# The s row of every block by way of a buffer in memory

## The edit

`s_hi`, `s_lo`, the eight products of each block and ScalarE's copy are gone. SyncE writes the block's four columns of `s_steep` to 512 floats in device memory, element by element, waits for that, and reads them back as one row spread over all 128 partitions. `set_s_steep(0)` moves ahead of VectorE's first dot product; the transfers of blocks 2 and 3 stand behind the output stores of blocks 0 and 1 in SyncE's order.

```diff
+        s_rows = nc.dram_tensor("s_rows", [N], F32, kind="Internal").ap()
...
         @block.sync
+            def spread_s(b):
+                row = s_rows[FIRST[b] * P:FIRST[b] * P + C]
+                sp.wait_ge(s_steep_ready, b + 1)
+                sp.dma_start(row.rearrange("(w p) -> p w", p=P),
+                             s_steep[:, FIRST[b]:FIRST[b] + W], allow_slow_non_contiguous=True).then_inc(s_written[b], 16)
+                if b >= 2:
+                    sp.wait_ge(score_ready, T * (b - 1))
+                sp.wait_ge(s_written[b], 16)
+                sp.dma_start(s_row[:, b % 2, :], row.rearrange("(a i) -> a i", a=1).partition_broadcast(P)) \
+                    .then_inc(s_row_ready[b], 16)
...
+            spread_s(0)
             sp.wait_ge(adj_loaded[0][G - 1], 16)
             sp.dma_start(w_src_b[:, :], ...)
+            spread_s(1)
-            for n in range(T):
...
+            for b in range(Q):
+                for n in range(FIRST[b], FIRST[b] + W):
...
+                if b + 2 < Q:
+                    spread_s(b + 2)
...
         @block.scalar
-            def take_s_row(b): ...
             high_part_of_h(1)
-            take_s_row(0)
             low_part_of_h(0)
...
                 if b + 1 < Q:
-                    if k == 4:
-                        take_s_row(b + 1)
...
         @block.vector
-                nc.vector.tensor_scalar(s_hi[:, tiles], dots[:, tiles, 1], STEEP, bias_steep[:, 0:1],
-                                        ALU.mult, ALU.add).then_inc(s_hi_ready, 1)
-            def set_s_lo(b): ...
...
                 if j == 0:
-                    dve.wait_ge(s_row_ready, b + 1)
+                    dve.wait_ge(s_row_ready[b], 16)
...
             for k in range(K):
                 norm_stats(k)
+            set_s_steep(0)
             sum_dot(8, 0)
...
             search(0, 2)
-            set_s_steep(0)
             sum_dot(12, 0)
-            set_s_lo(0)
...
         @block.tensor
-            def spread_s(b): ...
             def turn_best(b):
                 pe.wait_ge(folded, b + 1)
-                pe.wait_ge(s_row_ready, b + 1)
+                if b > 0:
+                    pe.wait_ge(gate_row_ready, b)
+                else:
+                    pe.wait_ge(spread_taken, 2)
...
             sum_h_lo(0)
-            spread_s(0)
...
-                    if j == SPREAD_S_AT[b + 1]:
-                        spread_s(b + 1)
```

More of the change, by code:

```diff
@@ L75, in gnn_layer @@
     GATES_AT = 5
-    SPREAD_S_AT = {1: 9, 2: 9, 3: 9}
     TURN_AT = {1: 11, 2: 10, 3: 10}
@@ L110, in gnn_layer @@
         s_steep = sb("s_steep", [P, T], F32)
-        s_hi = sb("s_hi", [P, T], F16)
-        s_lo = sb("s_lo", [P, T], F16)
+        s_rows = nc.dram_tensor("s_rows", [N], F32, kind="Internal").ap()
         mask = sb("mask", [P, SLOTS * T * C], F16)
@@ L178, in gnn_layer @@
         s_steep_ready = sem("s_steep_ready")
[L179 to L182, removed]
+        s_written = [sem(f"s_written{b}") for b in range(Q)]
+        s_row_ready = [sem(f"s_row_ready{b}") for b in range(Q)]
         diag_fixed = sem("diag_fixed")
@@ L294, in _ @@
                 sp.dma_start(x_sb[:, tiles, :], x_tiles[:, tiles, :]).then_inc(x_loaded[k], 16)
+            spread_s(0)
             sp.wait_ge(adj_loaded[0][G - 1], 16)
             sp.dma_start(w_src_b[:, :], w_src.rearrange("(a h) -> a h", a=1).partition_broadcast(P)).then_inc(w_src_loaded, 16)
-            for n in range(T):
-                sp.wait_ge(rest_added, n // W + 1)
-                sp.wait_ge(main_added, n + 1)
-                sp.dma_start(out_tiles[:, n, :], x_sb[:, n, :]).then_inc(stored, 16)
+            spread_s(1)
+            for b in range(Q):
+                for n in range(FIRST[b], FIRST[b] + W):
+                    sp.wait_ge(rest_added, b + 1)
+                    sp.wait_ge(main_added, n + 1)
+                    sp.dma_start(out_tiles[:, n, :], x_sb[:, n, :]).then_inc(stored, 16)
+                if b + 2 < Q:
+                    spread_s(b + 2)
             sp.wait_ge(stored, 16 * T)
@@ L409, in take_dots @@
                                      scale=1.0 / H_SCALE).then_inc(turned_dots_ready, 1)
[L411 to L416, removed]
             def take_gate_row(b):
@@ L766, in _ @@
                         set_s_steep(b + 1)
-                        set_s_lo(b + 1)
                     if k == FOLD_AT:
@@ L777, in _, with turn_best @@
         def _(pe):
-            def spread_s(b):
-                pe.wait_ge(s_lo_ready, b + 1)
+            def turn_best(b):
+                pe.wait_ge(folded, b + 1)
                 if b > 0:
```

## The program it belongs to

```python
h = jnp.maximum(_layernorm(x, axis=-1), 0.0)
s_src = jnp.einsum('bnh,h->bn', h, attn_w_src)
s_dst = jnp.einsum('bnh,h->bn', h, attn_w_dst)
scores = s_src[:, :, None] + s_dst[:, None, :] + attn_b[0]
scores = jax.nn.leaky_relu(scores, negative_slope=0.2)
scores = jnp.where(adj == 0, -jnp.inf, scores)
attn = jax.nn.softmax(scores, axis=-1)
out = x + jnp.einsum('bij,bjh->bih', attn, h)
```

## Baseline

| what | value |
|---|---|
| time, median of 3 runs | 225.81 us (225.67 to 226.0) |
| the profiled execution's own time | 226.51 us |
| its span on the slowest core | 224.7 us |
| TensorE products busy | 208.4 us (93%) |
| VectorE busy | 168.3 us (75%) |
| ScalarE busy | 138.6 us (62%) |
| software DMA queue (masks, gates, casts) | 44.1% of 16 engines |
| SyncE's DMA queue (x, w_src, out) | 12.4% of 16 engines |
| `w_src_b<-in_w_src`, a 2 KB row read to 128 partitions | 256.0 KB, lands after 5.7 us |
| chain that ended last | PE 81%, DVE 8%, ACT 3%, DMA 3%, issue 3% |

### Its profile

One profiled execution on the slowest core, in us unless ns is written; L12 is line 12 of the kernel. 1 busy time (PEld: TensorE's weight loads), 2 busy tenths in 40 slices (PEclk: granted clock), 3 DMA queues, 4 the chain that ended last, 5 costly groups with the idle time before them and its releaser, 6 DMA issues.

```text
span 224.7 us, 4508 instructions; the slowest of 8 cores (222.1 to 224.7 us)
## 1 busy us (share of the span) xinstructions
PE 208.4 (93%) x1729; PEld 122.7 (55%) x1729; DVE 168.3 (75%) x302; ACT 138.6 (62%) x206; POOL 38.4 (17%) x65
## 2 busy tenths in 40 slices
PE   1399998779999999999999999999999999999993
PEld 1099974335555555555555555555655555555551
DVE  0759994899999989999995589999638696552005
ACT  3196967678999666696975477799416275441000
POOL 2474960080000009100000510000006000000000
PEclk9999999999999999999999999999999999999999
DMA  6969999999991007989910297200006941000005
GB/s 119 290 253 191 141 187 228 186 174 197 187 172 23 1 3 98 169 142 197 211 32 3 41 165 170 93 3 0 0 3 94 173 138 67 3 0 3 0 0 187
DMA packets 14265, 24.41 MB, mean 109 GB/s; under 512 B 1059, under 2 KB 7971, under 8 KB 14244
## 3 DMA queue, kind: packets, MB, share of 16 engines
q0 software_dynamic: 9472, 15.47, 44.1%
q1 hardware_dynamic: 4624, 8.65, 12.4%
q10 hardware_dynamic: 148, 0.01, 0.0%
HBM read 21.24 MB, written 4.19 MB: 113 GB/s over the span
## 4 chain that ended last, share of the span: by engine, by line
PE 81%; DVE 8%; ACT 3%; DMA 3%; issue 3%; DVEq 0%; POOL 0%; ACTq 0%; POOLq 0%
PE acc L829 20%; PE acc L828 20%; PE acc L827 20%; PE acc L876 6%; PE acc L867 3%; PE acc_rest L840 3%; PE acc_rest L844 3%; DMA x_sb<-in_x 3%; PE acc_rest L842 3%; DVE score L642 2%; ACT open_d L396 1%; DVE prob_lo L649 1%; PE acc L889 1%; DVE best L570 1%; DVE stats L512 1%
## 5 line engine op out<-in xcount | busy, mean ns | idle before, releaser
L827 PE MATMUL acc<-h_hi,prob_hi 128*128 128x460 f16 x256 | 91.3, 357 | 1.1 <-DVE prob_lo L649 1.1
L829 PE MATMUL acc<-h_hi,prob_lo 128*128 128x460 f16 x256 | 91.4, 357 | 0.0
L828 PE MATMUL acc<-h_lo,prob_hi 128*128 128x460 f16 x256 | 91.4, 357 | 0.0
L436 ACT ACTIVATE prob<-score,dots 128x512 f32<-128x512 f32 x64 | 43.4, 715 | 21.3 <-DVE score L642 21.2
L656 DVE SCALAR_TENSOR_TENSOR prob_lo<-prob,prob_hi 128x1024 f16<-128x1024 f32 x30 | 36.7, 1223 | 11.8 <-ACT prob_hi L451 11.5
L451 ACT ACTIVATE prob_hi<-prob 128x1024 f16<-128x1024 f32 x30 | 31.7, 1057 | 16.8 <-PE acc L829 14.7
L829 PEld LDWEIGHTS acc<-h_hi,prob_lo 128*128 128x128 f16 x256 | 24.8, 97 | 25.0
L827 PEld LDWEIGHTS acc<-h_hi,prob_hi 128*128 128x128 f16 x256 | 24.7, 97 | 20.3 <-DVE prob_lo L649 1.6
L317 POOL DMA_DIRECT2D mask<-gate_row x11 | 14.4, 1795 | 121.5 <-ACT gate_row L425 121.5
L828 PEld LDWEIGHTS acc<-h_lo,prob_hi 128*128 128x128 f16 x256 | 24.8, 97 | 18.6
L642 DVE SCALAR_TENSOR_TENSOR score<-s_row,d_steep,mask 128x512 f32<-128x512 f32 x44 | 31.1, 749 | 0.0
(11 more groups left out here) (73 smaller groups left out, 203.5 us busy)
## 6 DMA issues: line engine op xcount, KB each, us to landing
mask<-in_adj POOLq DMA_DIRECT2D x16, 512.0 KB, 18.1
mask<-gate_row POOLq DMA_DIRECT2D x11, 512.0 KB, 8.8
x_sb<-in_x SPq DMA_DIRECT2D x8, 512.0 KB, 11.2
out<-x_sb SPq DMA_DIRECT2D x16, 256.0 KB, 3.0
h_hi<-h_full POOLq DMA_DIRECT2D x5, 256.0 KB, 11.4
w_src_b<-in_w_src SPq DMA_DIRECT2D x1, 256.0 KB, 5.7
score<-in_w_dst ACTq DMA_DIRECT2D x1, 2.0 KB
score<-in_b ACTq DMA_DIRECT2D x1, 0.0 KB
```

What stands on the lines that cost most here:

```text
L436: nc.scalar.activation(prob[:, q % 2, half, :], score[:, q % 2, half, :], ACT.Exp, bias=dots[:, j, 0:1]).then_inc(prob_ready, 1)
L827: nc.tensor.matmul(out_main, p_hi, hi[:, 0:MAIN], start=start, stop=False)
L828: nc.tensor.matmul(out_main, p_hi, lo[:, 0:MAIN], start=False, stop=False)
L829: last = nc.tensor.matmul(out_main, p_lo, hi[:, 0:MAIN], start=False, stop=stop)
```

## A guess before measuring

It took TensorE to bound the kernel from about 60 us, a ScalarE and VectorE chain before; 225.8 - 1.35 - 1.0 = 223.4 us, 8 times in 10 between 222.4 and 225.2.

## Measured

Run time went up by 15.2%.

The kernel after took 260.97 us (median of 4 runs, 258.96 to 263.87) against 225.91 us before: 1.152 times, with a 95% interval of 1.148 to 1.155. It is 35 us slower. The spans of the eight cores went from 222.1 to 224.7 us up to 251.9 to 259.5 us, so all cores lose.

What follows compares the result with a forecast made beforehand.

Steps and rivals of the forecast that it cites:

- The price of the write: Each block's element-wise write of 512 single floats: put at 3 us; with read and semaphores 9 to 11 us.
- a slack of 15.6 us: Block 2 before the change: column there at 110.97 us, first score starts at 126.56 us; the new path must fit.
- The price of the read: Reading the row back for all partitions: same shape as the w_src row, which landed after 5.7 us.
- Block 0: Startup: the new path for block 0 has over 20 us, with busy DMA engines.
- The way to a slower kernel: Write over 15 us misses the slack and TensorE's two pairs in hand at three block starts: some 2 us each, 229 us.
- The gains: Steady part 1.35 us and startup 1.0 us off 225.8 us, giving 223.4 us.
- the spreading products: Eight TensorE products per block, 0.45 us, removed for blocks 1 to 3 with nothing filling their place: 1.35 us.
- 1.0 us for the startup: ScalarE's copy of h's low part begins 1.3 us earlier without the row; most survives VectorE's wait: 1.0 us.
- VectorE's wait for the moved column: Startup: moved column calculation waits for the dots, estimated 1.3 us, less 0.3 us of small operations gone.

## Looking back

### Why the prediction was wrong

The main cause: the write puts 512 single floats side by side into a 2 KB stretch of memory, sixteen in every 64 bytes, and in this form it takes 7.5 to 25 us to land, while other transfers move slowly or not at all; with the read that has to wait for it, the row comes too late at every block's start. The kernel took 261.0 us in place of 225.9. The same 512 floats set 64 bytes apart, with the row read from elsewhere, landed after 1.9 to 4.5 us in blocks 1 to 3 and the kernel took 227.7 us; with the floats packed and the same row read from elsewhere it took 258.6 us; with the same 2 KB written as 128 pieces of 16 bytes, 223.2 us.

**The price of the write: the step that failed.** The prediction put the write at 3 us, with no row to rest on, and the whole new path (write, wait, read) at 9 to 11 us against a slack of 15.6 us, the time from a block's column to the first score that uses its row in the kernel before. The write took 7.5 us at the least and up to 19.3 us in blocks 1 to 3. The whole path took 22.5 us in block 1 of the slowest core (the write issued at 80.64 us, the row there at 103.17 us), and 19 to 26 us over all cores in blocks 1 to 3 (from the issue of the write to VectorE's first score). The slack was also read from block 2 alone, and block 1 has less. In the kernel before it is 12.6 us there, from the end of the column to the first score:

```profile
72.30 0.23 DVE L586 TENSOR_SCALAR s_steep<-dots,bias_steep 128x4 f32<-128x4 f32 x1
...
85.14 1.42 DVE L642 SCALAR_TENSOR_TENSOR score<-s_row,d_steep,gated 128x512 f32<-128x512 f32 x2
```

That would still have held 9 to 11 us. The Trainium skill, DMA: Bandwidth & Descriptors, section Specifications, names 512 bytes as the least piece for full rate and says that below it the DMA engines read, modify and write. Taken alone that rule makes all floats alike, packed or apart; in the measurements their place decided by 31 us (258.6 us packed, 227.7 us when 64 bytes apart). The size of a piece alone does not give the price; how closely the pieces lie counts too.

**The price of the read.** It was taken from a like transfer that landed after 5.7 us. Without the write it took 3.0 to 5.0 us in blocks 1 to 3, so this was on the safe side; with packed writes about, it took 4.3 to 15.3 us there. The prediction asked what each transfer takes by itself and did not ask what the write does to the others.

**Block 0: missed.** The prediction gave it "over 20 us" and took it for safe. Write and read took 17.9 and 15.0 us there, 33 us in all. The startup's masks and casts came late too: with the write alone, and nothing read behind it, the casts landed after 27.0 us in place of 14.6, and the kernel took 238.6 us. Nearly all of that loss lies ahead of block 1's column; in the rest of the kernel the write alone cost about 2 us at most. So the 8 to 10 us at the later block starts need the write and the read behind it.

**The way to a slower kernel: named, and far too small.** The prediction did name a write of over 15 us as the strongest way to lose, at 229 us. It counted 2 us at three block starts. The measured cost is 8 to 10 us at all four. TensorE uses up what it has in hand and then stands still, and when work comes back it first runs at a lower granted clock, a term that the prediction did not have. The mean over the slowest core fell from 1.000 to 0.934; windows of core 3, the slowest, around block 0's wait show it:

```profile
core 3: us, PE busy (x) PEld busy (x) DVE busy (x) ACT busy (x) POOL busy (x), PEclk, DMA share, GB/s
...
44.00:48.00 4.00, 3.75 (x10) 1.15 (x8) 0.60 (x2) 0.34 (x1) 3.36 (x6) 0.80 0.44 65
48.00:52.00 4.00, 0.00 (x0) 0.00 (x0) 0.00 (x0) 0.00 (x0) 1.48 (x3) 1.00 0.90 161
52.00:56.00 4.00, 0.00 (x0) 0.00 (x0) 1.84 (x3) 1.35 (x3) 0.00 (x0) 0.55 1.04 181
...
58.00:60.00 2.00, 2.00 (x18) 1.08 (x17) 1.97 (x4) 1.97 (x4) 0.00 (x0) 0.50 1.03 181
60.00:62.00 2.00, 2.00 (x8) 0.84 (x7) 1.96 (x4) 1.39 (x3) 0.00 (x0) 0.50 1.10 204
62.00:64.00 2.00, 2.00 (x21) 1.27 (x20) 1.97 (x5) 1.91 (x3) 0.00 (x0) 0.84 1.22 197
```

From 48 to 56 us TensorE does nothing, and meanwhile the granted clock falls from the upper level (2.4 GHz) to the lower (1.2 GHz): 0.55 is the mean of the last stretch of the standstill. Work is back at 56.78 us, and the clock stays at 0.50 until between 62 and 64 us. TensorE's busy time is 220.3 us against 208.4 us, with 32 products fewer. The clock's share can be estimated from such rows: after each of the four standstills core 3 works 5 to 6 us at the lower level, with a large product every 0.38 us in place of 0.20, which costs 2.5 to 3 us each time. That is some 11 of the 35 us; the rest is mostly standing still.

**The gains: the mechanism right, the size a little low.** The prediction counted 1.35 us for the spreading products taken out of the steady part and 1.0 us for the startup, 2.35 us and 223.4 us in all. With the row read and no write the kernel took 223.3 us, with the write in pieces of 16 bytes 223.2 us. These lie so near to 223.4 in part by luck: the kernel before took 226.2 us beside them and not 225.8, so the gain was 2.9 to 3.1 us. With the pieces of 16 bytes the stretch from block 1's column to the end is 150.9 to 151.1 us on the eight cores against 152.4 to 152.6 us before, 1.5 us; the median core reaches block 1's column at 69.1 us against 70.9 us, 1.8 us. In the startup of core 3 ScalarE's last copy of a high part of h ahead of it begins at 30.70 us before and at 30.76 us with the pieces of 16 bytes, and the low part at 34.81 and 33.51 us: 1.3 us earlier, as read from the trace. VectorE's wait for the moved column was 0.6 to 2.4 us on the eight cores (the prediction: 1.3 us), and on core 3 the whole 1.3 us arrive at block 1's column (71.36 and 70.06 us).

What stays open: why 16 floats in 64 bytes are so much slower than four pieces of 16 bytes in 64 bytes or one float in 64 bytes (a collision in the memory is argued from DMA engines that were idle while the write was pending, not shown), and where between them the border lies. It was not varied whether the number of pieces in a 64-byte stretch counts, or that they come from sixteen partitions (four with the pieces of 16 bytes). Open too is what held TensorE for the 4.80 us in block 2. Standstills of 0.6 to 5.8 us without a wait in the trace lie in blocks 1 to 3 of this kernel on all eight cores; the kernel before has none over 0.5 us. The packets of 16 KB that bring the engines' instructions took up to 8.4 us here and at most 2.2 us before, so they were held up as well; but none is recorded in core 3's 4.80 us, so that this is the reason is not shown.

### What to carry to other kernels

Before a value is sent through memory, look at how closely the small pieces of the transfer lie: here 512 single floats packed into 2 KB cost 35 us, and the same data in pieces of 16 bytes gained 3 us. A store's price is not its bytes, and a transfer with no like row in the trace is to be measured by itself first, or given a range as wide as the slack that it has to meet. A small slow write is not only late: other transfers, and as it seems even those of the neighbouring core, stand still or crawl beside it. And an engine that is made to stand still can come back slower: look at the granted clock behind the wait, not only at the wait.

### What was not expected of the hardware

- A write of 2 KB landed after 7.5 to 25 us when made of packed single floats, with the core's DMA engines idle in the middle of it (a share of 0.00 from 182 to 184 us on core 2, where the write had begun at 178.85 and landed at 186.6 us). At the DMA engines it does not show: its packets took 7 to 9 ns each, much as those of the same floats 64 bytes apart (7 to 12 ns in block 1 on core 3).
- The neighbouring core's transfer seems to be held up with it: core 2 moved 0 to 18 GB/s while its read and core 3's write were pending together, and 202 GB/s, masks included, soon after the write had landed; in block 3 each pair had one write of about 8 us and one of 14.5 to 17.6 us.
- In the startup, among the masks' transfers, the other forms of the 2 KB write took long too: 7.1 to 11.1 us in pieces of 16 bytes, 11.2 to 14.3 us as single floats 512 bytes apart, against 1.5 to 5.4 us later.
- Instructions were slow to come as well: packets of 16 KB took up to 8.4 us with the change and at most 2.2 us before.
